# One VectorE comparison for eight one-hots, a four-step state ring and a partner mask in a graph layer

**Trace summary.** One profiled execution on the slowest core, in us unless ns is written; L12 is line 12 of the kernel. 1 busy time (PEld: TensorE's weight loads), 2 busy tenths in 40 slices (PEclk: granted clock), 3 DMA queues, 4 the chain that ended last, 5 costly groups with the idle time before them and its releaser, 6 DMA issues.

```text
span 942.8 us, 15139 instructions
## 1 busy us (share of the span) xinstructions
PE 715.5 (76%) x2965; PEld 434.4 (46%) x2965; DVE 860.3 (91%) x1860; ACT 702.5 (75%) x1521; POOL 586.5 (62%) x601
## 2 busy tenths in 40 slices
PE   1466676677676677667775652999999999999996
PEld 1233343334332333334333321666666666666664
DVE  4899999999999999999999881899999999999997
ACT  0576776667676776767766520999999999999997
POOL 7777777777777777777777004755555555555540
PEclk9977767766768766866668755999999999999998
DMA  6234334433344444433443223333333333333331
GB/s 98 49 78 96 93 91 102 115 91 92 93 110 107 92 96 119 94 91 91 114 104 78 59 58 89 96 110 110 114 109 111 108 113 112 109 109 114 108 98 49
DMA packets 156760, 91.20 MB, mean 97 GB/s; under 512 B 70915, under 2 KB 147324, under 8 KB 156732
## 3 DMA queue, kind: packets, MB, share of 16 engines
q1 hardware_dynamic: 131464, 64.33, 24.1%
q0 software_dynamic: 18880, 25.73, 13.4%
q10 hardware_dynamic: 6392, 0.90, 0.7%
HBM read 52.21 MB, written 38.69 MB: 96 GB/s over the span
## 4 chain that ended last, share of the span: by engine, by line
DVE 29%; ACT 26%; issue 26%; PE 13%; DVEq 3%; DMA 2%; ACTq 1%; SPq 0%; POOL 0%; POOLq 0%
ACT sq L1058 6%; DVE state L704 6%; ACT h_n L1040 6%; ACT inv L1051 6%; DVE hot_c L754 5%; ACT z_sq L1045 3%; DVE hold L729 3%; DVE quot L715 3%; PE psum L891 3%; DVE below L698 3%; PE psum L884 3%; ACT o_t L1063 2%; PE psum L935 2%; PE psum L906 2%; DVE state L670 2%
## 5 line engine op out<-in xcount | busy, mean ns | idle before, releaser
L467 POOL DMA_INDIRECT x_src<-in_x_dram,src_idx x368 | 372.3, 1012 | 112.1 <-issue 111.5
L489 POOL DMA_INDIRECT agg<-seg_rows,pair_row x196 | 185.7, 947 | 156.7 <-DVE o_sum L802 111.5
L1024 ACT ACTIVATE off_p<-node_ids,minus_p 128x128 bf16<-128x128 bf16 x392 | 119.2, 389 | 23.8 <-DVE mid_cnt L574 23.8
L866 PE MATMUL psum<-state,ident 128*128 128x512 f32 x98 | 86.2, 977 | 55.4 <-DVE state L670 55.4
L935 PE MATMUL psum<-sq,mean_w 128*128 128x512 f32 x196 | 110.8, 647 | 10.8 <-ACT sq L1058 4.7
L927 PE MATMUL psum<-w_t,h_n 128*128 128x64 f32 x784 | 108.3, 281 | 1.7 <-ACT h_n L1040 1.7
L754 DVE TENSOR_SCALAR hot_c<-col_ids,dst_c,edge_w 128x196 bf16<-128x196 bf16 x392 | 106.1, 361 | 1.4 <-issue 1.4
L994 ACT ACTIVATE psum<-psum 128x512 f32<-128x512 f32 x49 | 28.5, 582 | 104.7 <-PE psum L870 104.7
L943 PE MATMUL psum<-o_t,w_t 128*128 128x256 f32 x392 | 101.6, 382 | 0.5 <-ACT o_t L1063 0.5
L927 PEld LDWEIGHTS psum<-w_t,h_n 128*128 128x128 f32 x784 | 94.9, 191 | 13.5 <-ACT h_n L1040 1.9
L1015 ACT ACTIVATE row_out<-psum,eps_col 128x1024 f32<-128x1024 f32 x49 | 54.6, 1114 | 61.8 <-PE psum L884 61.8
(11 more groups left out here) (167 smaller groups left out, 1464.2 us busy)
## 6 DMA issues: line engine op xcount, KB each, us to landing
seg_rows<-row_out SPq DMA_DIRECT2D x98, 256.0 KB, 2.9
x_src<-in_x_dram SPq DMA_DIRECT2D x97, 128.0 KB, 2.1
out_dram<-row_out SPq DMA_DIRECT2D x97, 128.0 KB, 1.8
e_sum<-in_edge_attr_dram SPq DMA_DIRECT2D x91, 128.0 KB, 2.5
x_src<-in_x_dram,src_idx POOLq DMA_INDIRECT x368, 2.5
agg<-seg_rows,pair_row POOLq DMA_INDIRECT x196, 2.5
e_sum<-in_edge_attr_dram ACTq DMA_DIRECT2D x6, 128.0 KB, 4.7
x_src<-in_x_dram,src_slot POOLq DMA_INDIRECT x24, 4.0
```

Source lines behind the costliest of these rows:

```text
L467: nc.gpsimd.indirect_dma_start(out=x_src[:, slot, k, half, :], out_offset=None, in_=x, in_offset=bass.IndirectOffsetOnAxis(ap=which, axis= ...
L489: nc.gpsimd.indirect_dma_start(out=agg[:, j % 4, 2 * q:2 * q + 2, :].rearrange("p k c -> p (k c)"), out_offset=None, in_=seg_rows[0:NO_ROW ...
L1024: ins = a.activation(off_p[:, 2 * k + half, :], node_ids[:, :], ACT.Abs, bias=minus_p[:, bass.ds(h.j * G + k, 1), half])
```

**Starting point.**

- time, median of 3 runs: 943.86 us (942.38 to 944.12)
- the profiled execution, its time / its span: 945.72 us / 942.8 us
- TensorE matmul busy: 715.5 us (76%)
- VectorE busy: 860.3 us (91%)
- ScalarE busy: 702.5 us (75%)
- GpSimd busy (indirect-DMA issue): 586.5 us (62%)
- DMA: 91.20 MB, mean 97 GB/s

**Computes.**

```python
msg = jax.nn.relu(x[src] + edge_attr) + EPS
m = jax.ops.segment_max(msg, dst, num_segments=N)
m = jnp.where(jnp.isfinite(m), m, 0.0)
e = jnp.exp(msg - m[dst])
denom = jax.ops.segment_sum(e, dst, num_segments=N)
alpha = e / denom[dst]
agg = jax.ops.segment_sum(alpha * msg, dst, num_segments=N)
out = agg + x
h = out @ W1.T + b1
h = jax.nn.relu(_layer_norm(h, g1, be1))
# the layer's result; the caller returns _layernorm(x + result)
return h @ W2.T + b2
```

**Patch.** Eight `hot_c` operations a step (compare and weigh, one for each 128 edges) become one comparison over pairs of half tiles; the weight goes into ScalarE's offset `minus_p` and `hot_p`'s scale and bias. `state` and `quot` become rings of four steps, so the copies of their last column run once in four steps. The copy into `snap` moves to ScalarE. A third mask (partner: an odd node whose even partner is the node before) is made once, stored, and spread by TensorE into `back_ps`, where VectorE multiplies it by `quot`; before, `same_bc == 0` did this. Node pairs without edges read a row of zeros, so the node stage's multiplication by `has` goes. Some tiles are laid over others.

```diff
-    NO_ROW = 2 * 2 * HALF
+    ZERO_ROW = 2 * 2 * HALF
+    NO_ROW = ZERO_ROW + 2
...
-        state = sb("state", [P, 2, 3, GROUP + 1])
+        state = sb("state", [P, 3, RE * GROUP + 1])
...
-        quot = sb("quot", [P, 2, GROUP + 1])
+        quot = sb("quot", [P, RE * GROUP + 1])
...
-        hot_c = sb("hot_c", [P, 2, 2 * G, NC], BF16)
+        hot_c = sb("hot_c", [P, 2, G, NC, 2], BF16)
...
+            then(v.tensor_tensor(step_rows[:, :, :], rawf[:, 1], rawf[:, 2], ALU.subtract), last=False)
+            then(v.tensor_scalar(odd_rows[:, :, :], raw[:, 1], 1, None, ALU.bitwise_and))
+            v.scalar_tensor_tensor(same_rows[:, 2], step_rows[:, :, :], 1.0, odd_rows[:, :, :],
+                                   ALU.is_equal, ALU.mult).then_inc(masks_made, 1)
...
-            then(v.tensor_scalar(edge_w[:, :, :], int_a[:, :, :], 0.25, 0.25, ALU.mult, ALU.add))
-            then(v.tensor_tensor(edge_w[:, :, :], edge_w[:, :, :], new_node[:, :, :], ALU.mult))
-            then(v.tensor_scalar(edge_w[:, :, :], edge_w[:, :, :], 1.0, None, ALU.add))
+            then(v.scalar_tensor_tensor(edge_w[:, :, :], int_a[:, :, :], 1.0, new_node[:, :, :], ALU.add, ALU.mult))
+            then(v.scalar_tensor_tensor(minus_p[:, :, :], edge_w[:, :, :], -0.0625, minus_p[:, :, :], ALU.mult, ALU.add))
...
-            column = dve.value_load(mid_int[0:1, 1:2], min_val=0, max_val=GROUP - 1)
...
-                v.tensor_scalar(pair_row[:, :, :], upto[:, :, :], -1.0, 0.0, ALU.add, ALU.max).then_inc(p_dve, 1)
+                v.scalar_tensor_tensor(upto[:, :, :], upto[:, :, :], float(-1 - ZERO_ROW), some[:, :, :],
+                                       ALU.add, ALU.mult).then_inc(mid_made, 1)
+                dve.wait_ge(mid_made, 3)
+                v.tensor_scalar(pair_row[:, :, :], upto[:, :, :], float(ZERO_ROW), None, ALU.add).then_inc(p_dve, 1)
...
-                if s and not (s.known and s.j == NI - 1):
+                if s and s.slot == RE - 1 and not (s.known and s.j == NI - 1):
 
                     dve.wait_ge(maxed, s.j + 1)
-                    wait(dve, drop_made, s.j)
-                    v.tensor_copy(state[:, 1 - s.slot % 2, 0, 0:1], state[:, s.slot % 2, 0, GROUP:GROUP + 1]).then_inc(carried, 1)
+                    v.tensor_copy(state[:, 0, 0:1], state[:, 0, RE * GROUP:]).then_inc(carried, 1)
...
+                    dve.wait_ge(partner_spread, q.j + 1)
+                    dve.wait_ge(divided, q.j + 1)
+                    if q.slot == 0:
+                        wait(dve, quot_carried, q.turn)
+                    v.tensor_tensor(back_ps[:, 0, :], back_ps[:, 0, :], quot[:, late(q.slot)], ALU.mult).then_inc(starts_made, 1)
+                    if q.slot == RE - 1 and not (q.known and q.j == NI - 1):
+                        v.tensor_copy(quot[:, 0:1], quot[:, RE * GROUP:]).then_inc(quot_carried, 1)
...
-                    wait(dve, rows_made, q.j)
-                    v.scalar_tensor_tensor(back_ps[:, 0, :], same_bc[:, q.slot, :], 0.0, quot[:, q.slot % 2, 0:GROUP],
-                                           ALU.is_equal, ALU.mult).then_inc(starts_made, 1)
-                    if not (q.known and q.j == NI - 1):
-                        v.tensor_copy(quot[:, 1 - q.slot % 2, 0:1], quot[:, q.slot % 2, GROUP:GROUP + 1]).then_inc(quot_carried, 1)
...
-                    v.tensor_copy(snap[C:P, bass.ds(r.j, 1), :].rearrange("p a q -> p (a q)"),
-                                  state[C:P, r.slot % 2, :, bass.ds(column + 1, 1)].rearrange("p q a -> p (q a)")).then_inc(snapped, 1)
...
-                    for k in range(G):
-                        for half in range(2):
-                            ins = v.tensor_scalar(hot_c[:, h.slot % 2, 2 * k + half, :], col_ids[:, :],
-                                                  dst_c[:, bass.ds(h.j * G + k, 1), half],
-                                                  edge_w[:, bass.ds(h.j * G + k, 1), half], ALU.is_equal, ALU.mult)
-                    ins.then_inc(hot_c_made, 1)
+                    v.tensor_tensor(hot_c[:, h.slot % 2],
+                                    col_ids[:, :, :].rearrange("p (a c) h -> p a c h", a=1).broadcast_to((P, G, NC, 2)),
+                                    dst_c[:, bass.ds(h.j * G, G), :].rearrange("p (k a) h -> p k a h", a=1).broadcast_to(
+                                        (P, G, NC, 2)), ALU.is_equal).then_inc(hot_c_made, 1)
...
-                    v.tensor_tensor(agg[:, s.slot % 4], agg[:, s.slot % 4],
-                                    has[:, bass.ds(s.j, 1), :, :].rearrange("p b q (k a) -> p (b q k) a", a=1).broadcast_to(
-                                        (P, G, C)), ALU.mult).then_inc(agg_cut, 1)
-                    dve.wait_ge(agg_cut, s.j + 1)
...
                 if q:
+                    wait(pe, rows_made, q.j)
+                    pe.sem_inc(back_open, 1)
+                    t.matmul(back_ps[:, 0, :], pick[:, 2, :], masks[:, bass.ds(q.j * GROUP, GROUP)],
+                             start=True, stop=True).then_inc(partner_spread, 1)
                     pe.wait_ge(divided, q.j + 1)
...
-                        ins = t.matmul(count_ps, hot_p[:, h.slot % 2, n, :], hot_c[:, h.slot % 2, n, :],
+                        ins = t.matmul(count_ps, hot_p[:, h.slot % 2, n, :], hot_c[:, h.slot % 2, n // 2, :, n % 2],
...
                 q = slot.step(-2)
+                if q:
+                    act.wait_ge(a_made, q.j + 1)
+                    a.activation(snap[C:P, bass.ds(q.j, 1), :].rearrange("p a q -> p (a q)"),
+                                 state[C:P, :, bass.ds(column + (q.slot * GROUP + 1), 1)].rearrange("p q a -> p (q a)"),
+                                 ACT.Copy).then_inc(snapped, 1)
...
-                    a.activation(hot_p[:, h.slot % 2], off_p[:, :, :], ACT.Relu, scale=-1.0,
-                                 bias=one_col[:, 0:1]).then_inc(hot_p_made, 1)
+                    a.activation(hot_p[:, h.slot % 2], off_p[:, :, :], ACT.Relu, scale=-4.0,
+                                 bias=most_col[:, 0:1]).then_inc(hot_p_made, 1)
```

More of the change, by code:

```diff
@@ L96, in gnn_resnorm @@
     assert TG <= P and NC <= 256 and N < 65535
-    NO_ROW = 2 * 2 * HALF
+    ZERO_ROW = 2 * 2 * HALF
+    NO_ROW = ZERO_ROW + 2
+    MASKS = 6
     SUMS_MADE = 7
@@ L140, in gnn_resnorm @@
         in_run = sb("in_run", [P, TILES])
-        up_to_mid = sb("up_to_mid", [P, 2, TILES, 2])
         int_a = sb("int_a", [P, TILES, 2], I32)
         minus_p = sb("minus_p", [P, TILES, 2])
[L144 to L147, removed]
+        dst_c = sb("dst_c", [P, TILES, 2], BF16)
+        col_of = sb("col_of", [P, TILES, 2])
+        same_rows = sb("same_rows", [P, 3, 4, P], BF16)
+        odd_rows = sb("odd_rows", [P, 4, P], I32)
+        masks = sb("masks", [MASKS, HALF], BF16)
+        pick = sb("pick", [MASKS, 3, P], BF16)
+        zero_row = sb("zero_row", [1, 2, C])
         mid_i = sb("mid_i", [P, 2], I32)
@@ L189, in gnn_resnorm @@
         codes = sb("codes", [P, NB, 2], I32)
-        code_part = sb("code_part", [P, 3, NB, 2], I32)
-        has = sb("has", [P, NB, 2, 2])
+        code_part = sb("code_part", [P, 2, NB, 2], I32)
+        odd_has = sb("odd_has", [P, NB, 2])
+        some = sb("some", [P, NB, 2])
         upto = sb("upto", [P, NB, 2])
@@ L196, in gnn_resnorm @@
         pair_row = sb("pair_row", [P, NB, 2], I32)
-        agg = sb("agg", [P, 4, G, C])
+        agg = log_d[:, :, :].rearrange("p s n -> p (s n)").rearrange("p (r k c) -> p r k c", r=4, k=G)
         x_in = x_src[:, :, :, :, :].rearrange("p t k h c -> p (t k h c)").rearrange("p (r k c) -> p r k c", r=R, k=G)
-        o_sum = sb("o_sum", [P, 4, G, C])
+        o_sum = sb("o_sum", [P, 2, G, C])
         o_t = sb("o_t", [P, 2, 2, P])
[L202 to L206, removed]
+        sq = below[:, :, :].rearrange("p s (r n) -> p s r n", r=2)
+        inv = e_exp[:, :, :].rearrange("p s (r n) -> p s r n", r=2)
+        h_n = e_msg[:, :, :].rearrange("p s (r q n) -> p s r q n", r=2, q=2)
+        rows_free = row_out[:, :, :, :, :, :].rearrange("p s k h w c -> p (s k h w c)").rearrange("p (a n k c) -> p a n k c", a=2, n=4, k=G)
+        z = rows_free[:, 0]
         z_sq = sb("z_sq", [P, 2, G, C])
@@ L211, in gnn_resnorm @@
         z_inv = sb("z_inv", [P, 2, G])
-        res = late[:, 1]
+        res = rows_free[:, 1]
         pads_set = sem("pads_set")
@@ L220, in gnn_resnorm @@
         zero_set = sem("zero_set")
+        snap_set = sem("snap_set")
         prep = sem("prep")
@@ L224, in gnn_resnorm @@
         masks_out = sem("masks_out")
+        zero_stored = sem("zero_stored")
         masks_here = sem("masks_here")
@@ L230, in gnn_resnorm @@
         mid_counted = sem("mid_counted")
+        column_made = sem("column_made")
         mid_made = sem("mid_made")
@@ L254, in gnn_resnorm @@
         quot_carried = sem("quot_carried")
+        back_open = sem("back_open")
+        partner_spread = sem("partner_spread")
         starts_made = sem("starts_made")
```

(79 more changed lines are left out.)

47 lines of the change are left out of this document (23 added, 24 removed).

**Outcome.** New time over old: 1.0137, so slower.

The changed kernel takes 957.56 us (median of 4 runs, 953.90 to 959.65) against 943.99 us for the kernel before: ratio 1.0137, 95% interval 1.0099 to 1.0176. It is slower by 13.6 us, which is clear of the noise, although VectorE's busy time fell from 860.3 to 754.1 us.

The account below looks back on a forecast made before the run. The prediction took VectorE as full in the edge stage with GpSimd right behind, limiting the gain to its lead: 18 + 3 - 1 = 20 us, and some for freer gathers, giving 920 us, range 895 to 937.

Parts of the forecast that it names:

- the wait that was named and left out: Edge stage, VectorE: a new wait of about 0.2 us a step for the partner matmul, called possible.
- 18 + 3 - 1 us: Whole kernel: 18 us from GpSimd's lead, 3 from the node stage, less 1 for the preparation, 20 us saved.
- VectorE's loss of work as the saving: Edge stage: VectorE, full at 391.70 of 400 us, loses 0.8 to 1.6 us a step, 35 to 70 us over the stage.
- GpSimd's lead: Edge stage end: last gather issued near 521 us, VectorE adds it near 540; a faster VectorE can use up some 18 us.
- The hope of 10.0 us a step: Edge stage: with gathers at the node stage's 0.95 us, a step needs 10.0 us, freeing another 20 us or more.
- The rival named for a slower kernel: Edge stage: long two-tensor comparison holds up GpSimd 1 us a step, leaving about 970 us; slower given chance 0.08.
- forecast 3 us shorter: Node stage: the mask's 0.42 us leaves each of 98 steps, but ScalarE's work stays, so 3 us is expected.
- forecast 1 us longer: Preparation: expected to get about 1 us longer.

**Why the prediction was wrong.**

The prediction was 920 us, 24 us faster; measured were 957.6 us, 13.6 us slower.

**The main cause.** In each step of the edge stage TensorE runs the drop matmuls, which form by how much the running maximum changed; their result is used on VectorE one turn later. The change put a new small matmul, which spreads the partner mask, behind them in TensorE's queue, and made VectorE's hold start (the operation that makes the starting values of the scan that holds the value from the node before) wait for it. Before, nothing on VectorE needed the drop matmuls within their own turn. Now they stand in the ring of waits between VectorE and TensorE that sets the step. With the old test (`same_bc == 0`) in place of the partner matmul, which leaves out the zeros for some node pairs and is otherwise the same work, the changed kernel took 932.1 us instead of 957.6 us; with the same matmul issued ahead of the drop matmuls, 935.9 us; with the matmul kept in place and VectorE not waiting for it, 931.9 us. So the matmul's work costs nothing that shows, and the tie costs 22 to 25 us, more than the whole loss of 13.6 us.

**How the tie costs 25 us.** Some 0.16 us a step is VectorE's longer way to the end of the hold scan, about 8 us over 48 steps. The larger part, 0.40 us a step, lies behind the hold scan, where TensorE runs the hold transposes, the one-hot matmuls and the message transposes, and the next step's first scan waits for the last of them. That stretch ran at a granted clock of 0.58 in the changed kernel and of 0.71 with the old test, although the mean from 100 to 500 us is nearly the same, 0.70 and 0.72. The steps fall into two kinds. With the old test, 13 of 36 steps ran the drop matmuls at a clock of 1.00 and the stretch behind the hold scan at 0.50, and that stretch took 3.4 us; the other 23 ran the drop matmuls at 0.53, where half clock is free (they end 5.5 us after the step's start and VectorE does not wait for them), and the stretch at 0.83, in 2.35 us. The changed kernel has 14 steps of the first kind, again with 3.4 us. In its other 22 the drop matmuls ran at 0.55, but the stretch only at 0.63, in 2.97 us; and VectorE waited 0.33 us on average before the hold start, up to 0.71 us in a step of 11.56 us that ran at half clock throughout. So the tie makes the cheap steps dear; stretches below 2.5 us are 3 of 36 in the changed kernel and 12 of 36 with the old test. That the tie brings this about is shown by the runs; by what course the low clock then comes to fall on this stretch is not settled.

**The step that failed: the wait that was named and left out.** The prediction said "a new wait of about 0.2 us for the partner matmul is possible", and its sum, 18 + 3 - 1 us, has no term for it. As a size it was near: VectorE sat idle 0.24 us a step before the hold start, 0.10 us of which is there without the matmul too. As a price it was not: the step took 10.88 us with the tie and 10.32 us without it. In a ring a wait is not paid from slack; it is added to the step, and here the step grew by more than the wait itself. Without the tie the changed kernel took 932 to 936 us, which lies within the stated range of 895 to 937 us, at its slow end.

**A second step that failed: VectorE's loss of work as the saving.** The prediction took the step for VectorE's sum because it was busy 391.7 of 400 us, and let "0.8 to 1.6 us a step" come back until GpSimd's lead was used up. The loss of work was real (the one comparison took 0.97 us, the eight 2.18 us). But the step was a ring with two limits almost equal in its last part: in the kernel before, behind the hold scan, VectorE's add, comparisons and copy took 2.76 us, and TensorE's matmuls ended 2.77 us after it in the mean, about 3.3 us at half clock. Nearly all that the change took from VectorE lay there, beside TensorE. The comparison alone, put into the kernel before, gave 7 us, although VectorE's busy time fell by 53 us. So the limit that the prediction gave for the saving was not the one that bound it: with the old test in place of the partner matmul, VectorE never waited for a gather and waited 63.7 us for the message transposes. That this kernel still lands in the range is partly luck.

**GpSimd.** The prediction gave GpSimd's lead, some 18 us by its estimate, as the limit of the gain. A limit of that kind is there, but the changed kernel as it was built did not come to it: with the message transposes issued ahead of the one-hot matmuls it took 927.3 us, at 10.3 us a step, and VectorE's add then waited 15.5 us for gathers. The hope of 10.0 us a step was not met. The rival named for a slower kernel, that the long comparison holds GpSimd up by 1 us a step, did not hold in the changed kernel: a gather took 985 ns, 1012 before, and GpSimd waited 14.3 us for VectorE's add.

**Smaller terms.** The node stage was forecast 3 us shorter and got 0.8 us shorter: ScalarE is busy 323.3 of 335 us there as before, and the operation of VectorE that scales the first norm now has 51.1 us of idle time before it, all ended by ScalarE, instead of 11.0 us. The preparation was forecast 1 us longer and the first maximum scan came 1.6 us earlier.

**What to carry to other kernels.**

An engine that is 98% busy in a stage sets its pace only if the next thing that it would wait for is far away; look, for the part of the step in which work is removed, when the other engine's result for the next operation arrives. A new producer on an in-order queue inherits everything that stands ahead of it (here, moving one matmul ahead of the drop matmuls took the kernel from 957.6 to 935.9 us), so a small matmul belongs ahead of long work that its consumer does not need. Where an engine's clock changes between two levels, count each stretch of a ring at the lower one too.

**What the runs showed of the hardware.**

The two-byte comparison of two tensors, 128x1568 with repeated operands whose innermost pair is contiguous, took 0.97 us, 0.62 ns an element; the four-byte additions of two tensors of 512 elements took 0.67 us, 1.3 ns an element. The Trainium skill's page "VectorE: DVE Perf Modes", section "The perf-mode tier table (the rule you actually need)", gives an operation on two tensors in SBUF twice the rate on two-byte data that it has on four-byte data; this trace agrees, 0.62 against 1.3 ns, with repeated operands too.

TensorE read the one-hot columns at every second element in the changed kernel: the eight one-hot matmuls of a step took 0.86 us at full and 1.51 us at half clock, against 0.84 and 1.51 us from adjacent columns before, so the stride cost next to nothing.

The partner matmul, 0.38 to 0.63 us in each step, did not show in the time where nothing waited for it (931.9 us with it, 932.1 us without).

TensorE's granted clock changed between its two levels within a step, and the same message transposes took 0.60 us at 1.00 and 1.06 us at 0.50.
